# Three kinds of PSUM copies and two products moved to VectorE in a chunked selective scan

## What was changed

VectorE makes the copy of z of the second chunk, of transposed tokens of the third pair of tiles, and of dbl from the third chunk on, which ScalarE made. The dbl copy stands two half-steps later in VectorE's list than it did in ScalarE's. VectorE also makes the products of units 10 and 18 (group 2 of the first block of the second and of the third chunk), which GpSimd made, with B from `bc_rep`.

```diff
+DVE_ALSO = (10, 18)
...
 def on_dve(s):
-    return s < NG or s % NG in DVE_N
+    return s < NG or s % NG in DVE_N or s in DVE_ALSO
...
                 if c >= 2:
                     sp.wait_ge(pool_prod, pool_made(W * (c - 1) - 1))
+                    sp.wait_ge(dve_prod, dve_made(W * (c - 1) - 1))
                     sp.wait_ge(cmul_done, W * (c - 1))
...
             def copy_dbl(c):
                 act.wait_ge(*full("dbl", c))
-                if c >= 2:
-                    act.wait_ge(bc_stored, 16 * (c - 1))
-                    act.wait_ge(b_full, c - 1)
...
-                    if c > 0 and q == before(c, "XD"):
+                    if c == 1 and q == before(c, "XD"):
                         copy_dbl(c)
-                    if c > 0 and q == before(c, "Z_ACT"):
+                    if c > 1 and q == before(c, "Z_ACT"):
                         copy_z(c)
-                    if 1 < c < len(TR_TILES) and q == before(c, "TR_ACT"):
+                    if 2 < c < len(TR_TILES) and q == before(c, "TR_ACT"):
                         copy_transposed(c)
...
             def product_with_b(s):
                 c, k, n = unit(s)
-                first = min(i for i in range(NG) if i not in DVE_N)
-                if n == first:
+                if s == min(i for i in range(s - n, s - n + NG) if not on_dve(i)):
...
+            def copy_transposed(c):
+                dve.wait_ge(*full("transpose", c))
+                a, b = TR_TILES[c]
+                ts(ht[:, DC - 1 + P * a:DC - 1 + P * b], bank_of("transpose", c)[:, 0:P * (b - a)], normw[:, 0:1],
+                   normb[:, 0:1], ALU.mult, ALU.add).then_inc(free_sem("transpose", c), 1)
+
+            def copy_z(c):
+                dve.wait_ge(*full("z", c))
+                nc.vector.tensor_copy(zs[:, :, tok(c)], halves(bank_of("z", c), CH[c])).then_inc(free_sem("z", c), 1)
+
+            def copy_dbl(c):
+                dve.wait_ge(*full("dbl", c))
+                dve.wait_ge(bc_stored, 16 * (c - 1))
+                dve.wait_ge(b_full, c - 1)
+                nc.vector.tensor_copy(xd[0:DR + 2 * DS, c % 2, 0:CH[c]], bank_of("dbl", c)[0:DR + 2 * DS, 0:CH[c]]
+                                      ).then_inc(free_sem("dbl", c), 1)
...
+                if s in DVE_ALSO:
+                    dve.wait_ge(bc_loaded[c], 16 * NP)
+                    tt(segments(s)[:, :, 1:], replicas(du_rep, c)[:, :, k, :],
+                       bc_of(c)[:, 0, n, :].unsqueeze(1).broadcast_to([P, J, CH[c]]), ALU.mult).then_inc(dve_prod, 1)
+                    return
...
                 if q == NORM0:
                     norm0(2)
+                if q == before(2, "TR_ACT"):
+                    copy_transposed(2)
+                if q == before(1, "Z_ACT"):
+                    copy_z(1)
+                for c in range(2, NC):
+                    if q == before(c, "XD") + 2:
+                        copy_dbl(c)
```

## The program it belongs to

```python
h = layernorm(hidden_states) * norm_w + norm_b
x, z = split(h @ in_proj_w.T)                  # 256 channels each
x = silu(causal_conv4(x) + conv_b)
dt, B, C = split(x @ x_proj_w.T, [64, 80])     # "dbl": 64 + 16 + 16 columns
dt = softplus(dt @ dt_proj_w.T + dt_proj_b)
h_t = exp(dt_t * A) * h_(t-1) + (dt_t * x_t) * B_t     # 16 states per channel
y = sum_n(h_t[n] * C_t[n]) + x * D
out = (y * silu(z)) @ out_proj_w.T + residual
```

## Where the time went without the edit

| | |
|---|---|
| median of 3 runs | 177.82 us (176.09 to 178.27) |
| the profiled execution | 176.08 us, its span on the slowest core 174.3 us |
| TensorE | 130.8 us busy (75%) |
| VectorE | 132.6 us busy (76%) |
| ScalarE | 130.2 us busy (75%) |
| GpSimd | 124.0 us busy (71%) |

### One profiled run, no edit

The page is one execution under the profiler, slowest core; times in us unless marked ns, Lnnn a source line. Parts: engine busy times, 40 slices in busy tenths (PEclk is TensorE's granted clock), DMA queues, the critical chain, the costliest instruction groups (busy, mean ns, idle before and its releaser), DMA issues. The chain is left out here.

```text
span 174.3 us, 2625 instructions; the slowest of 8 cores (171.8 to 174.3 us)
## 1 busy us (share of the span) xinstructions
PE 130.8 (75%) x782; PEld 77.4 (44%) x784; DVE 132.6 (76%) x237; ACT 130.2 (75%) x296; POOL 124.0 (71%) x101
## 2 busy tenths in 40 slices
PE   6899975979672796972499438996496998799760
PEld 2145862567360373450265313661241675457530
DVE  5177299587849998849998975999999699945433
ACT  2516798999997579997596999556989369747932
POOL 0308733699699799999999999999999948501000
PEclk9999999659968589699569985899968799858985
DMA  4700737589949794066991004366000001000010
GB/s 52 236 4 5 183 50 196 188 166 220 215 98 246 187 211 104 7 119 173 196 229 46 0 6 69 79 91 132 14 0 4 0 0 30 2 4 19 26 32 15
DMA packets 10000, 15.91 MB, mean 91 GB/s; under 512 B 2561, under 2 KB 7297, under 8 KB 9986
## 3 DMA queue, kind: packets, MB, share of 16 engines
q1 hardware_dynamic: 9986, 15.75, 39.4%
HBM read 13.15 MB, written 2.59 MB: 90 GB/s over the span
## 5 line engine op out<-in xcount | busy, mean ns | idle before, releaser
L1232 DVE TENSOR_TENSOR_SCAN st<-dec,st 128x996 f32<-128x996 f32 (+2 forms) x40 | 73.6, 1859 | 10.0 <-ACT dec L896 9.3
L1090 POOL TENSOR_TENSOR yc<-st,bc_rep 128x992 f32<-128x992 f32 (+2 forms) x39 | 70.5, 1823 | 12.2 <-DVE st L1232 12.2
L896 ACT ACTIVATE dec<-dt_rep,head 128x248 f32<-128x248 f32 (+2 forms) x156 | 59.0, 421 | 8.8 <-DVE st L1232 8.7
L1069 POOL TENSOR_TENSOR st<-du_rep,bc_rep 128x992 f32<-128x992 f32 (+2 forms) x18 | 36.0, 1998 | 1.6 <-DMA bc_rep<-bc_rows 1.6
L596 PE MATMUL by_bank<-yc,mid 128*32 128x248 f32 (+2 forms) x320 | 25.7, 404 | 6.2 <-POOL yc L1090 6.2
L1215 DVE TENSOR_TENSOR st<-du_rep,by_bank 128x992 f32<-128x992 f32 (+2 forms) x18 | 17.8, 1010 | 0.9 <-PE by_bank L580 0.9
L502 PE MATMUL bank<-ht,wcx 128*128 128x248 f32 (+1 forms) x64 | 16.0, 402 | 1.3 <-ACT zs L844 1.3
L502 PEld LDWEIGHTS bank<-ht,wcx 128*128 128x128 f32 x64 | 12.5, 220 | 5.5 <-issue 2.3
L596 PEld LDWEIGHTS by_bank<-yc,mid 128*32 128x32 f32 x320 | 7.2, 118 | 17.4 <-POOL yc L1090 10.7
L905 ACT ACTIVATE rs<-mv,eps 128x2 f32<-128x2 f32 (+2 forms) x14 | 4.1, 294 | 10.7 <-DVE mv L1165 5.6
L641 PE MATMUL bank<-xm,tail 128*128 128x256 f32 (+3 forms) x18 | 7.5, 521 | 3.1 <-ACT u L832 2.3
(11 more groups left out here) (172 smaller groups left out, 235.6 us busy)
## 6 DMA issues: line engine op xcount, KB each, us to landing
dt_rep<-dt_rows SPq DMA_DIRECT2D x24, 124.0 KB, 4.0
du_rep<-du_rows SPq DMA_DIRECT2D x24, 124.0 KB, 4.3
bc_rep<-bc_rows SPq DMA_DIRECT2D x12, 186.0 KB, 4.4
tail<-in_tail SPq DMA_DIRECT2D x1, 800.0 KB, 6.3
dt_rows<-dtv SPq DMA_DIRECT2D x6, 124.0 KB, 3.4
du_rows<-duv SPq DMA_DIRECT2D x6, 124.0 KB, 2.7
bc_rep<-bc_rows SPq DMA_DIRECT2D x4, 156.0 KB, 3.3
dt_rep<-dt_rows SPq DMA_DIRECT2D x8, 62.0 KB, 2.9
```

What stands on the lines that cost most here:

```text
L896: last = activate(cols[:, j, 1:], times[:, j, :], ACT.Exp, scale=a_cols[:, J * k + j, n:n + 1])
L1069: tt(segments(s)[:, :, 1:], replicas(du_rep, c)[:, :, k, :], bc_of(c)[:, 0, n, :].unsqueeze(1).broadcast_to([P, J, CH[c]]), ALU.mult).then ...
L1090: tt(products_of(s), segments(s)[:, :, 1:], bc_of(c)[:, 1, n, :].unsqueeze(1).broadcast_to([P, J, CH[c]]), ALU.mult).then_inc(cmul_done, 1)
L1232: nc.vector.tensor_tensor_scan(states, dec[s % 2][:, 0:size], states, 0.0, ALU.mult, ALU.add).then_inc(scan_done, 1)
```

## Expected

GpSimd, VectorE and ScalarE were taken to hold the kernel in turn between 47 and 131 us. Gains of 1.0 and 1.2 us less 0.2 us gave 2.0 us off 177.82: 175.8 us, between 173.2 and 178.0 us.

## Timing with the edit

Run time went up by 0.72%.

The changed kernel takes 178.37 us (median of 19 runs, 177.27 to 179.84), the kernel before 177.07 us (19 runs, 176.09 to 178.28). The ratio is 1.0072, 95% interval 1.0043 to 1.0100: it is slower by 0.7%, some 1.3 us, where 2.0 us off were forecast. Executions more than 1.5% above the fastest of the same kernel are left out of the ratios of the experiments, and the profile of the kernel with the z copy alone moved is of such a one (179.34 us) and is read only up to scan 8.

A forecast was written before the change was run, and what follows sets the result against it.

The forecast's parts named there:

- the dbl copies: Three chunk boundaries: ScalarE loses a 0.37 us copy on the chain ahead of each, about 0.35 us each, 1.0 us gained.
- GpSimd's relief: After unit 18: GpSimd, saturated from there on, gains a lead of at most 2.3 us; half counted, 1.2 us; unit 10 nothing.
- the early copies: First chunk: copies of z and transposed tokens, where each engine still waits for others, counted at plus 0.2 us.
- The holes at the boundaries: Ahead of scans 9 and 17: VectorE's waits of 2.49 and 2.28 us hold its new products, about 1.16 us each, free.
- the dt projection isn't later: Chunk boundaries: VectorE copies dbl behind its first product of the chunk, about when ScalarE did, so no delay.
- The other side: Between boundaries: VectorE the true limit, softplus late each time, products and five copies only half covered; about 180 us.

## Looking back

### Why the prediction was wrong

The forecast took two gains, 1.0 us for the dbl copies and 1.2 us for GpSimd's relief, less 0.2 us for the early copies, and came to 2.0 us off; measured were 1.3 us more. The main cause of the loss is the copy of z of the second chunk, which the forecast had put down as a small thing. Moved alone to VectorE it made the kernel slower by 0.50% (ratio 1.0050, interval 1.0019 to 1.0081); with it and the copy of transposed tokens put back on ScalarE, and all the rest of the change kept, the kernel stood at 1.0017 (0.9991 to 1.0043) instead of 1.0072. So the two early copies cost about 1.0 us in the changed kernel, where 0.2 us were counted. The larger part of the miss is on the other side of the sum: without them the kernel was level with the one before within its interval (0.3 us slower) and not 2.2 us faster. The gains put down to the dbl copies and to GpSimd's relief did not arrive.

**The step that made the loss: the early copies at plus 0.2 us.** The forecast reasoned that in the first chunk each engine waits for others anyway. That was true of ScalarE at that place and not of VectorE. In the kernel before, scan 3 starts at 33.61 us, and VectorE's product of unit 5 and scan 4 (35.69) follow with no wait. ScalarE made the z copy (0.56 us) in time that it had to spare, and then waited another 0.23 us for VectorE. On VectorE the copy takes 0.65 us between scans 3 and 4. Scan 4 moves by about that (2.66 us after scan 3, before 2.08; with the z copy alone moved 3.20, since there it waits 0.43 us for the z projection as well). The decays of unit 6 need the decay bank that scan 4 frees, so ScalarE, relieved of the copy, now waits 1.32 us for it (1.31 or 1.32 us on each of the eight cores). ScalarE's later work of this chunk (its table load, silu, the decays of unit 8) is what scan 8 waits for, with little slack to take the delay up: the table load ahead of the decays of unit 8 came 0.64 us later in the changed kernel and 0.70 us later with the z copy alone moved (all such figures are means of eight cores, counted from scan 2, against the kernel before). With the z copy alone scan 8 came 0.63 us later, with the z and token copies 0.62 us. In the changed kernel it came only 0.31 us later, as ScalarE no longer makes the dbl copy (0.37 us) behind that table load; with both early copies put back it came 0.20 us earlier. From there on these two kernels stay 0.5 to 0.7 us apart, at scan 17 (0.86 us later and 0.31 us later), at scan 25 (1.35 and 0.67) and at the last scan (0.99 and 0.47).

A wait of 1.09 us that VectorE had for TensorE just behind did swallow part of the delay on VectorE itself: scan 7 came only 0.04 us later with the z copy alone moved. But the delay had gone over to ScalarE by then, and ScalarE handed it back at scan 8. Slack on one engine, a few instructions further on, covers nothing for the engine that waits on an instruction ahead of it.

**The holes at the boundaries: right in place.** The forecast had VectorE make the products of units 10 and 18 inside its waits ahead of scans 9 and 17. They are there, at 1.17 and 1.16 us, and scan 9 still waits 1.39 us for ScalarE behind its one. With these two products alone moved the ratio was 0.9961 (0.9929 to 0.9993), about 0.7 us off, where the forecast counted 1.2 us for GpSimd's relief; the medians, 176.66 and 176.64 us before, show nothing off.

**GpSimd's relief: not seen in the whole.** The forecast took GpSimd for the limit from unit 18 on and VectorE for the next one. A product of 2.27 us gone is not 2.27 us of lead, and GpSimd's wait for VectorE's scans grew from 12.2 to 16.2 us over the kernel. In the changed kernel GpSimd just waits for scan 8 in place of making the product of unit 10, 4.06 us in all, where before it made that product meanwhile. And its next C product (the states of unit 8 times C) becomes longer, 2.98 us instead of 2.10, while VectorE's new product runs beside it; the same at unit 16 (2.99 us instead of 2.15). So GpSimd loses some 0.85 us at each place of what it was given, and scan 15 waits for its product 0.86 us, before 0.60. The Trainium skill names this: "GPSIMD Engine Reference", section Specifications, lists GpSimd's interface to SBUF as shared with VectorE, with contention when a VectorE instruction has two SBUF inputs. The trace agrees: VectorE's other products read B from PSUM, and beside them (the one at 87.06 us before, for instance) the C product stayed at 2.16 us.

**The dbl copies at 1.0 us gain: 0.4 us by the ratio, and perhaps nothing.** Moved alone, they gave 0.9977 (0.9951 to 1.0003), with level medians. At the first boundary scan 8 came 0.33 us earlier, as forecast for each. At the second the copy cost as much as it had gained: from scan 16 to scan 17 it was 4.90 us before and 5.22 to 5.24 us in all four kernels that have this copy on VectorE, the changed one among them, against 4.85 us with the two products alone moved and 4.87 us with the z and token copies alone moved (means of eight cores). The forecast's "the dt projection isn't later" failed here. VectorE makes the copy behind scan 15 and the product of unit 16, at 72.94 us, 1.42 us ahead of scan 16, where ScalarE made it 2.04 us ahead. ScalarE then stands 1.04 us ahead of the table load of its softplus, for the dt projection (1.04 to 1.35 us on seven of the eight cores; no core had such a wait before). At the third boundary the cores differ too much to tell.

**The other side.** The forecast named a way to be slower: VectorE the true limit, its products and copies only half covered, about 180 us. Its direction was right, and so was its softplus that comes late, at one boundary of three; but products and dbl copies cost nothing by themselves, and the copy that made the loss was the z copy.

**What adds up and what doesn't.** The parts alone are 0.9961, 0.9977 and 1.0079; their product is 1.0017, and the whole has 1.0072 (1.0043 to 1.0100). The intervals of the four ratios taken together leave some 0.6% either way, and the medians multiply to 1.0084 where the whole has 1.0073, so it isn't shown that a part of the loss exists only together. The early copies cost about as much in the changed kernel (0.0055) as the z copy alone (0.0050).

If anything doesn't add up, it is the gains: products and dbl copies multiply to 0.9938, and together, without the early copies, they gave 1.0017 (0.9991 to 1.0043). The traces have one place for it. Wherever the two products are on VectorE, scan 15 comes 7.65 to 7.80 us after scan 12, otherwise 7.40 to 7.49. With the products alone moved, scan 16 makes that up (4.43 us after scan 15, before 4.74); with the dbl copies on VectorE as well it doesn't (4.65), since the dbl copy stands behind scan 15. Scan 17 came 0.04 us later with the products alone, 0.01 us earlier with the dbl copies alone, and 0.31 us later with both. With the last dbl copy back on ScalarE and all else changed the ratio was 1.0036 (1.0008 to 1.0064), which points to that copy, but its interval overlaps that of the whole, and the traces of the two show the same time (8.14 and 8.03 us) from the scan ahead of that copy to the softplus. How much of the missing gain each of these has stays open.

### What to carry to other kernels

Before a small piece of work goes to another engine, look at the two gaps around its new place: if the taking engine runs through there without a wait and others wait on its next instruction, its whole length goes into the chain, however much the giving engine gains. A job on the chain also takes its place in the order of the new engine: the same kind of dbl copy gained 0.33 us at one boundary and lost as much at the next, behind a scan that came later. Where two engines hand each other work unit by unit, compare them by who waits for whom at that unit, not by their sums of busy time. And relief for an engine that makes the moved work while it would have to wait otherwise is worth nothing there.

### What the runs showed of the hardware

- A VectorE product of 128x992 f32 with both inputs in SBUF stretched GpSimd's product of the same size beside it to 2.97 to 2.99 us, at both places on all eight cores of the changed kernel; beside a VectorE product with one input in PSUM it took 2.10 to 2.15 us.
- The same PSUM copies take about as long or longer on VectorE: z (128x496) 0.65 us against 0.56 on ScalarE, dbl (96x248) 0.41 against 0.37.
- With the z and token copies alone moved, one VectorE instruction near the end, far from both, started 0.38 us later after its input was there, on all eight cores alike (a wait of 1.80 us instead of 1.42). It sits on the path to the end, so a part of that kernel's 0.79% belongs to it and not to the copies. With the two products alone moved, two of the eight cores had 0.27 us of it; the other kernels have none, and nothing that was run tells where it comes from.
